# A vision transformer block: last rows, first blocks and second layers rearranged

**Trace summary.** The page is one execution under the profiler, slowest core; times in us unless marked ns, Lnnn a source line. Parts: engine busy times, 40 slices in busy tenths (PEclk is TensorE's granted clock), DMA queues, the critical chain, the costliest instruction groups (busy, mean ns, idle before and its releaser), DMA issues.

```text
span 783.3 us, 18119 instructions
## 1 busy us (share of the span) xinstructions
PE 706.8 (90%) x5542; PEld 427.0 (55%) x5542; DVE 560.8 (72%) x1645; ACT 535.5 (68%) x1654; POOL 425.3 (54%) x474
## 2 busy tenths in 40 slices
PE   5999999999999999998999978569999999999970
PEld 3455655655655556555655545316666556666650
DVE  2576688788788777778788886626778677777760
ACT  1467676576576576676577666229998889998970
POOL 0310100176576575657576677403677767767774
PEclk9999999999999999999999995569999999999995
DMA  9667686566555564544544312396879979979630
GB/s 342 264 247 171 200 215 170 194 209 177 207 191 162 215 227 167 213 156 159 209 176 155 123 31 56 84 217 145 202 192 225 209 192 227 208 188 224 172 88 18
DMA packets 98021, 141.45 MB, mean 181 GB/s; under 512 B 51828, under 2 KB 87797, under 8 KB 93941
## 3 DMA queue, kind: packets, MB, share of 16 engines
q1 hardware_dynamic: 76437, 114.97, 48.6%
q10 hardware_dynamic: 9712, 14.33, 7.9%
q0 software_dynamic: 11776, 11.00, 5.2%
HBM read 123.60 MB, written 18.55 MB: 181 GB/s over the span
## 4 chain that ended last, share of the span: by engine, by line
PE 60%; DVE 17%; DMA 9%; ACT 5%; issue 4%; POOL 2%; SPq 2%; ACTq 0%; POOLq 0%; DVEq 0%
PE psum L476 12%; PE psum L515 6%; PE psum L501 6%; PE psum L612 4%; PE psum L685 4%; PE psum L667 3%; PE psum L697 3%; PE psum L489 3%; DMA out_sorted<-sorted_result,block_rows 3%; PE psum L658 3%; DMA block_pair<-store 3%; POOL out_sorted L1459 2%; PE psum L675 2%; DVE nmax L1207 2%; PE psum L544 2%
## 5 line engine op out<-in xcount | busy, mean ns | idle before, releaser
L1434 POOL DMA_INDIRECT store<-rows_all,row_at x192 | 199.3, 1038 | 61.4 <-issue 59.6
L1459 POOL DMA_INDIRECT out_sorted<-sorted_result,block_rows x176 | 174.1, 989 | 93.8 <-DVE sorted_result L1351 53.0
L476 PE MATMUL psum<-xt,tok_w_sb 128*64 128x392 f32 x768 | 154.1, 511 | 6.7 <-DMA xt<-x_in 6.7
L1446 POOL TENSOR_TENSOR h_store<-hidden_hi,hidden_lo 128x394 f32<-128x394 f32 x32 | 32.8, 1026 | 173.7 <-DVE hidden_lo L1310 129.5
L760 ACT ACTIVATE probs<-psum,nmax 99x197 f32<-99x197 f32 x256 | 107.3, 431 | 9.9 <-DVE nmax L1207 9.8
L870 ACT ACTIVATE pair_gelu<-psum,block_pair 128x128 f32<-128x128 f32 x352 | 98.0, 374 | 18.3 <-PE psum L687 17.0
L1207 DVE TENSOR_REDUCE nmax<-psum 99x2 f32<-99x394 f32 x128 | 69.0, 559 | 30.0 <-PE psum L489 29.6
L501 PEld LDWEIGHTS psum<-mats_sb,probs 99*99 99x99 f32 x512 | 54.1, 173 | 57.0 <-ACT probs L769 35.8
L501 PE MATMUL psum<-mats_sb,probs 99*99 99x99 f32 x512 | 70.2, 272 | 9.1 <-ACT probs L769 8.3
L1327 DVE SCALAR_TENSOR_TENSOR weighted<-psum,b_sb,wb 128x394 f32<-128x394 f32 x64 | 40.2, 628 | 50.9 <-PE psum L667 34.8
L476 PEld LDWEIGHTS psum<-xt,tok_w_sb 128*64 128x64 f32 x768 | 47.9, 137 | 51.7 <-issue 43.3
(11 more groups left out here) (185 smaller groups left out, 1511.2 us busy)
## 6 DMA issues: line engine op xcount, KB each, us to landing
xt<-x_in SPq DMA_DIRECT2D x31, 2352.0 KB, 9.3
block_pair<-store SPq DMA_DIRECT2D x176, 129.5 KB
wb<-w_rows ACTq DMA_DIRECT2D x32, 394.0 KB
block_rows<-store SPq DMA_DIRECT2D x176, 34.0 KB
store<-rows_all,row_at POOLq DMA_INDIRECT x192
out_sorted<-sorted_result,block_rows POOLq DMA_INDIRECT x176
xt<-x_in SPq DMA_DIRECT2D x3, 784.0 KB, 6.4
out_dense<-result ACTq DMA_DIRECT2D x7, 197.0 KB
```

The lines of the kernel that those rows point to most:

```text
L476: last = nc.tensor.matmul(tok_bank[D * half:D * half + D, 0:2 * PATCHES], tok_w_sb[:, c, :], xt[p][:, c, half, :], start=(c == 0), stop=(c ...
L1434: nc.gpsimd.indirect_dma_start(sorted_rows, bass.IndirectOffsetOnAxis(row_at[:, u // BATCH, r:r + 1], 0), rows_all[:, u, m, :], None).then ...
L1459: nc.gpsimd.indirect_dma_start(out_sorted, bass.IndirectOffsetOnAxis(block_rows[s][:, ID:ID + 1].bitcast(u32), 0), sorted_result[s][:, :], ...
```

**Old kernel.**

- time, median of 3 runs (lowest to highest): 784.71 us (784.5 to 788.27)
- profiled execution: its time, its span: 785.18 us, 783.3 us
- TensorE, its weight loads: 706.8 us (90%), 427.0 us (55%)
- VectorE, ScalarE, GpSimd: 560.8 us (72%), 535.5 us (68%), 425.3 us (54%)
- mean granted clock: 0.95
- DMA: 141.45 MB, 181 GB/s

**Computes.**

```python
h = tok(x)                                   # 16x16 patches of 128 images (3,224,224) -> (128,196,64), W and b
h = concatenate([cls_tok, h], axis=1)        # 197 tokens an image, 64 wide
h = h + attn(layernorm(h))                   # q=hn Wq', k=hn Wk', softmax(q k' / 8) hn, one head
h = h + moe(layernorm(h))
def moe(x):                                  # E = 8 experts, top 2, D = 64, H = 128
    xn = layernorm(x) * gamma + beta
    logits = xn @ Wr + br
    top_vals, top_idx = top_k(logits, 2);  w = softmax(top_vals)
    y = 0
    for e in range(8):
        y += (gelu(xn @ W1[e] + b1[e]) @ W2[e] + b2[e]) * w_full[..., e]
    return y
```

**Change tried.** The second layers of a block now hold the gelu output as weights and stream the expert's weights, so that the result has tokens in partitions and needs no turn back and no copy; the bias is added by a product of a column of selectors, broadcast, with a matrix of all biases in two parts. Its two PSUM banks alternate. The blocks lead the dense rounds by two (LEAD) and no longer trail them by four (SKEW); the first two groups are begun before the last steps of the first stage. The last 32 row scatters are issued as 20 and 12 in two steps, not 8 in each of four. The routing of the dense quads begins one step earlier, and SyncE loads the first wb after six blocks. Memory for blocks and wb is laid out anew.

```diff
-    SKEW = 4
+    LEAD = 2
+    LAST_ROUND = TURNS + 2
-        DENSE_START = SPARSE + BATCH + 2
+        DENSE_START = SPARSE + BATCH + 1
+        def weights_piece(u, piece):
+            half, e = piece // 2, E // 2 * (piece % 2)
+            rows = w_rows[E * half + e:E * half + e + E // 2, u, :, :].rearrange("e k n -> e (k n)")
+            return (wb[u % 2][D * half:D * half + D, e:e + E // 2, :], rows.unsqueeze(0).to_broadcast([D, E // 2, T]))
...
                 sp.wait_ge(rows_scattered, 16 * SPARSE * PIECES)
-                sp.wait_ge(pv_done, 2 * NQ)
+                sp.wait_ge(tok_done, NQ)
                 for first in range(0, NB, READ):
+                    if first == READ:
+                        sp.wait_ge(w_saved, 16 * SAVES)
+                        for piece in range(4):
+                            sp.dma_start(*weights_piece(0, piece)).then_inc(wb_loaded[0], 16)
...
                 def turn_blocks(k):
+                    if k == 0:
+                        pe.wait_ge(exp_done, 4 * NQ)
...
                 def pair_second_layers(k):
                     pe.wait_ge(pair_gelu_ready, k + 1)
-                    wait(pe, pair_y_ready, k)
+                    wait(pe, sorted_ready, first_block(k - 1))
                     for n, b in enumerate(group(k)):
                         weights = block_pair[b % SLOTS]
+                        to = pair_y_banks[k % 2][:, n, :]
+                        picked = weights[:, 2 * P + 2:2 * P + 3].to_broadcast([P, P]).bitcast(f32r)
+                        nc.tensor.matmul(to, picked, b2_parts[:, :], start=True, stop=False)
                         for h in range(2):
-                            last = nc.tensor.matmul(pair_y_bank[D * h:D * h + D, n, :],
-                                                    weights[:, P + D * h:P + D * h + D],
-                                                    pair_gelu[k % 2][:, n, h, :], start=True, stop=True)
+                            last = nc.tensor.matmul(to[:, D * h:D * h + D], pair_gelu[k % 2][:, n, h, :],
+                                                    weights[:, P + D * h:P + D * h + D], start=False, stop=(h == 1))
-                def turn_back(k):
...
-                pe.wait_ge(logits_ready, NQ)
-                pe.wait_ge(log2_ready, DENSE)
-                pe.wait_ge(exp_done, 4 * NQ)
-                for r in range(TURNS + SKEW + 4):
-                    k = r - SKEW
+                steps(step, {-1: set_up, 0: banks_free, NQ: lambda: turn_blocks(0)})
+                for r in range(-LEAD, LAST_ROUND + 1):
+                    k = r + LEAD
+                    if r == 0:
+                        pe.wait_ge(logits_ready, NQ)
+                        pe.wait_ge(log2_ready, DENSE)
...
-                def take_pair_y(k):
...
-                steps(step)
+                steps(step, {NQ: lambda: take_turned(0)})
...
-                steps(step, {-1: set_up_attention})
-                for r in range(TURNS + SKEW + 4):
+                def first_blocks():
+                    for begun in range(LEAD):
+                        blocks_of_round(begun - 5, begun)
+
+                steps(step, {-1: set_up_attention, NQ: first_blocks})
+                for r in range(-1, LAST_ROUND + 1):
-                    blocks_of_round(r - SKEW - 4, r - SKEW + 1)
+                    blocks_of_round(r + LEAD - 3, r + LEAD + 1)
...
+                def scattered(u):
+                    last_batch = SPARSE - BATCH
+                    if u <= last_batch:
+                        return PIECES * max(u, 0)
+                    return PIECES * last_batch + 20 if u == last_batch + 1 else PIECES * SPARSE
...
+                    begun, end = scattered(u), scattered(u + 1)
+                    if weighed_phase == 1:
+                        scatter_rows(range(begun, begun + 3))
                         weights_by_token(weighed_batch)
-                        scatter_rows(u)
+                        scatter_rows(range(begun + 3, end))
+                    else:
+                        scatter_rows(range(begun, end))
```

More of the change, by code:

```diff
@@ L105, in vit_block_program @@
         b2_sb = sb("b2_sb", [P, E])
+        b2_rows_sb = sb("b2_rows_sb", [D, P])
+        b2_parts = sb("b2_parts", [P, P], f32r)
+        b2_hi = sb("b2_hi", [D, P], f32r)
         pair_bias = sb("pair_bias", [P, PAIRS, 3])
@@ L109, in vit_block_program @@
         eps2 = sb("eps2", [P, 1])
-        widths = (PAIRS, ROWS_BATCH, SORTED_BATCHES * ROWS_BATCH, PIECES * PIECES, PAIRS, 2, SPARSE * PIECES, PAIRS * PAIRS)
+        widths = (PAIRS, ROWS_BATCH, SORTED_BATCHES * ROWS_BATCH, PIECES * PIECES, PAIRS, 2, SPARSE * PIECES, PAIRS * PAIRS,
+                  PAIRS)
         tables_sb = sb("tables_sb", [P, sum(widths)])
         ends = [sum(widths[:k + 1]) for k in range(len(widths))]
-        pair_key, valid, elsewhere, earlier, region, block_number, token_id, up_to = (
+        pair_key, valid, elsewhere, earlier, region, block_number, token_id, up_to, bias_rows = (
             tables_sb[:, e - w:e] for e, w in zip(ends, widths))
@@ L239, in vit_block_program @@
         TABLE_VEC = 15
+        PAIR_BIASES = 2 * (E - 1) + 1
         def stages(t):
@@ L281, in vit_block_program @@
             rows_flat = rows_all[:, :, :, :].rearrange("p q m r -> p (q m) r")
-        wb = [sb(f"wb{p}", [P, E, T]) for p in range(2)]
+        block_rows = [sb(f"block_rows{s}", [P, ROW]) for s in range(SLOTS)]
+        block_pair = [sb(f"block_pair{s}", [P, PAIR_COLS]) for s in range(SLOTS)]
         gelu = [sb(f"gelu{b}", [P, 2, T]) for b in range(4)]
         weighted = [sb(f"weighted{b}", [P, T]) for b in range(2)]
+        with_lo = [sb(f"with_lo{s}", [P, D]) for s in range(2)]
         result = [sb(f"result{p}", [P, T]) for p in range(2)]
-        block_rows = [sb(f"block_rows{s}", [P, ROW]) for s in range(SLOTS)]
-        block_pair = [sb(f"block_pair{s}", [P, PAIR_COLS]) for s in range(SLOTS)]
+        wb = [sb(f"wb{p}", [P, E, T]) for p in range(2)]
         normed = [sb(f"normed{s}", [P, GROUP, 2, D]) for s in range(2)]
@@ L292, in vit_block_program @@
         pair_gelu = [sb(f"pair_gelu{s}", [P, GROUP, 2, P]) for s in range(2)]
-        pair_y = [sb(f"pair_y{s}", [P, GROUP, P]) for s in range(2)]
-        with_lo = [sb(f"with_lo{s}", [P, D]) for s in range(2)]
         sorted_result = [sb(f"sorted_result{s}", [P, D]) for s in range(SLOTS)]
@@ L299, in vit_block_program @@
         y_bank = banks[2]
-        xT_bank, z_lo_bank, z_hi_bank, pair_y_bank, back_bank = (
+        xT_bank, z_lo_bank, z_hi_bank, *pair_y_banks = (
             bank[:, 0:GROUP * P].rearrange("p (g c) -> p g c", c=P) for bank in banks[3:8])
@@ L365, in _ @@
                         sp.wait_ge(setup_vec, SETUP_ALL)
-                        sp.wait_ge(pair_bias_ready, 4 * (E - 1))
+                        sp.wait_ge(pair_bias_ready, PAIR_BIASES)
                     if 0 <= i < E - 1:
@@ L692, in pair_second_layers @@
                     pe.wait_ge(pair_gelu_ready, k + 1)
-                    wait(pe, pair_y_ready, k)
+                    wait(pe, sorted_ready, first_block(k - 1))
                     for n, b in enumerate(group(k)):
                         weights = block_pair[b % SLOTS]
+                        to = pair_y_banks[k % 2][:, n, :]
+                        picked = weights[:, 2 * P + 2:2 * P + 3].to_broadcast([P, P]).bitcast(f32r)
+                        nc.tensor.matmul(to, picked, b2_parts[:, :], start=True, stop=False)
                         for h in range(2):
-                            last = nc.tensor.matmul(pair_y_bank[D * h:D * h + D, n, :],
-                                                    weights[:, P + D * h:P + D * h + D],
-                                                    pair_gelu[k % 2][:, n, h, :], start=True, stop=True)
+                            last = nc.tensor.matmul(to[:, D * h:D * h + D], pair_gelu[k % 2][:, n, h, :],
+                                                    weights[:, P + D * h:P + D * h + D], start=False, stop=(h == 1))
                     last.then_inc(pair_y_done, 1)
-                def turn_back(k):
[L703 to L707, removed]
-                pe.wait_ge(logits_ready, NQ)
-                pe.wait_ge(log2_ready, DENSE)
-                pe.wait_ge(exp_done, 4 * NQ)
-                pe.wait_ge(h1_ready, NQ)
-                pe.wait_ge(xc2_ready, NQ)
-                for r in range(TURNS + SKEW + 4):
-                    k = r - SKEW
+                steps(step, {-1: set_up, 0: banks_free, NQ: lambda: turn_blocks(0)})
[4 more added lines that the diff above has]
+                        pe.wait_ge(log2_ready, DENSE)
+                        pe.wait_ge(h1_ready, NQ)
+                        pe.wait_ge(xc2_ready, NQ)
                     if 0 <= k - 3 < TURNS:
@@ L719, in _ @@
                         second_layer(r - 2)
-                    if 0 <= k < TURNS:
+                    if 0 < k < TURNS:
                         turn_blocks(k)
```

(81 more changed lines are left out.)

12 lines of the change are left out of this document (5 added, 7 removed).

**Predicted.** The prediction took several engines to bound the dense stage almost at once, TensorE and GpSimd staying close; first output scatter at 516 us, 64 rounds of 3.54 us (227 us) and 2 us for the last landing gave 745 us, range 733 to 760.

**After the run.** Slower: a run takes 4.5% more time than it did.

The changed kernel takes 821.5 us (median of 4 runs, 819.11 to 824.61) against 785.55 us for the kernel before on the same chips: a ratio of 1.0449, 95% interval 1.0419 to 1.0479. It is slower by 36 us. In the profiled execution the span grows from 783.3 to 817.1 us, 33.8 us.

What follows compares the result with a forecast made beforehand.

Steps and rivals of the forecast that it cites:

- the first term: TensorE in the dense rounds: products of the second layers (L697) grow from 39.8 to perhaps 45 us over 180 us.
- the term of the bias: TensorE in the dense rounds: the new bias product adds 15 to 20 us over 180 us.
- The 22.3 us of the turn back: TensorE in the dense rounds: loses the turn back, 22.3 us over 180 us, about balanced by bias and wider loads.
- The limit by GpSimd: Output scatters of the dense stage: about 1.27 us for each of 176 blocks, 223 us; 2.75 scatters or 3.5 us a round.
- The start: Before the dense rounds: first output scatter near 516 us, 21 us earlier than 537.2.
- Three terms: Start: last rows without gaps, about 4 us earlier; dense weights asked for earlier; VectorE's wait for blocks, 6 us late.
- The wait of VectorE for blocks ahead of the last routing: Start of the dense stage: VectorE waits for blocks before the last routing work, put at 6 us late.
- ScalarE's load: ScalarE in the dense rounds: loses the copy of second layers, 41.2 us over 180 us.
- The way the time could end on the other side: TensorE pays 0.25 us more a block: rounds of 4.25 us, 272 us from 516, about 790 us; slower given 0.04.

**Why the prediction was wrong.**

The prediction said 745 us (733 to 760), faster; it came out at 821.5 against 785.6, slower by 4.5%. The sum was: first output scatter at 516 us, 64 rounds of 3.54 us, 2 us for the last landing. In the profiled execution the first output scatter came at 528.2 us, and from there to the end of the span 288.9 us passed and not 229: 12 us of the miss lie ahead of the rounds, 60 in them.

**The main cause: TensorE's cost of the new second layers.** The prediction let the products of the second layers grow from 39.8 to about 45 us over 180 us, added 15 to 20 us for the bias, took 22.3 us off for the turn back, and so kept TensorE's round near its old length. The step that failed is the first term: the products measured 64.5 us, and that for 112 blocks where 132 had passed. The old products loaded 64 columns of the expert's weights and streamed 128; two of them, for the two halves of the output, ran side by side in 0.11 us, 0.22 us a block. The new ones load 128 columns of gelu output, stream 64, fill the whole output and go one by one at 0.11 us, 0.44 us a block. Their streamed columns would allow more: with only 64 of the columns loaded, and the bias product left out, they went one by one in 0.057 us. So the loaded columns set the new price, and the exchange gained nothing from streaming half as many. The Trainium skill has the load in "TensorE: Matmul & The Clock Gate", section "LDWEIGHTS (loading the stationary operand)": a load takes the columns over 1.2 in ns, whatever the depth, which is 107 ns for 128 and 53 for 64; the 0.11 us of the full load and the 0.057 of the half load agree. The Trainium skill's "TensorEngine Tiling (Array Packing)", section "When to Use Tiling", advises, when the right-hand side has 64 columns or fewer, to swap the two operands and to tile the columns of the array, by two at 64. The kernel before had that form, its pairs of products in the trace agree, and the change left it.

Per four rounds (11 blocks) TensorE got 3.1 us more: 2.4 for the second layers of the blocks (44 products at 0.11 us and not 0.055), 0.6 for the dense second layers, which take 0.81 us and not 0.66 since they now follow products of another weight shape, and 0.1 for the bias products, which took the place of the turn back at nearly its price (0.12 us a block for 0.11). The four rounds went from 14.6 to 17.6 us, at a granted clock of 1.00 in both. With the second layers of before put back alone the kernel took 786.5 us; with the new ones put alone into the kernel before it took 820.5 (one run). They are the whole loss. Without the bias product the changed kernel took 798.9 us (one run), in the spans 0.114 us less for each of 176 blocks, or 15 us for the 132 of the prediction's rows: the term of the bias was of the right size. The 22.3 us of the turn back were busy time of its own; what leaves TensorE's chain with it is 0.11 us a block, 14.5 us for 132.

**The limit by GpSimd.** 176 scatters of 1.27 us are 223 us, and the prediction set the round by them and by TensorE at 3.54 us. TensorE needed 3.65 us a round even before (14.6 over four), so there was little to win from relieving ScalarE: with the copies of second layers gone, 40.7 us of busy time, ScalarE only waited longer, 77.0 us for the turned blocks.

**The start.** The first output scatter was put at 516 us and came at 528.2. Three terms were wrong. The row scatters were to end 4 us earlier and ended 1.9 us later: GpSimd had issued them nearly without gaps before, so bunching the last 32 saved 2.0 us (45.1 for 47.1), and they began at 454.4 us and not at 450.6. The wait of VectorE for blocks ahead of the last routing was put at 6 us; the last routing weights came at 519.3 us, 13.3 later than before. And the blocks after the sixth stood behind 1.6 MB of dense weights, so that TensorE waited until 522.3 us for a third group: the pair weights of its last block took 8.2 us from issue to landing.

Repairing these one by one didn't help. With the second layers of before and the row scatters spread again the last attention step ended 7 us earlier, and the kernel took 790.7 us; VectorE then stood 8.0 us for the first block. With the blocks begun after the last steps too, and the dense weights loaded later, it took 789.7 us, with a wait of 9.5 us for a block inside the first rounds. From 510 to 520 us the DMA engines' share is at 1.0 or above in the kernel before and in the changed one, and the granted clock is 0.50 (the level of 1.2 GHz) in both: every order needs the first blocks and the first dense weights out of the same few microseconds after the rows are out.

**The gain of the new order.** With the old second layers it was nil (ratio 1.0022, interval 0.9984 to 1.0059), though its first output scatter came 6.7 us earlier. Late loads took part of that: with a quarter of the dense weights' bytes from the third dense quad on, it took 776.3 us and the kernel before, with as few bytes, 778.2. Their last scatters begin at the same 768.2 us. The rest is TensorE: the kernel before starts its dense rounds at 506.4 us while no block is there, and the new order starts them at 524 to 528 us, with the blocks (518.7 with the first blocks begun after the last steps). It moves work from the end of the stage to its start, where TensorE now waits, and the two cancel. This last is read from the traces; no run separates it.

**What was right.** ScalarE's load fell as said. The way the time could end on the other side was named as it happened, TensorE paying 0.25 us more a block with rounds of 4.25 us and 790 us; it was 0.27 us a block, 4.4 us a round, from a later start, and 821.5 us. It got a chance of 0.04, though no row of before had a product that loads 128 columns and streams 64. The nearest was the turn back, a product that loads 128 and streams 128: at its 0.11 us, four of them would be 0.44 us a block, and the old ones took 0.22.

**What to carry to other kernels.**

Count the columns that a product loads as well as those that it streams: exchanging the operands to save a transposition pays only if the loaded side doesn't become the wide one. Look also at whether two products for two halves of the output start together in the trace, and whether the new form still lets them. When TensorE has no idle time, a copy that is taken from another engine brings nothing, and a product that is put in its place is paid in full. Before work is moved ahead of a barrier, ask what lands there first: the earlier start is worth only what the loads behind the barrier allow.

**What the runs showed of the hardware.**

Two products with 64 weight columns each, for the lower and the upper 64 partitions of the output, start together: in the kernel before a pair passed every 0.11 us. A product with 128 weight columns took 0.11 us alone, with 64 streamed columns as with 128, and one with 64 weight columns and 64 streamed 0.057.

Changing the shape of the weights from one product to the next costs some 0.15 us. The first bias product (128 rows, 128 columns) after the dense first layers (64 rows, 128 columns) took 0.26 us and the next ones 0.12; with half loads (64 columns) between them every one took 0.26; and the untouched dense second layers (64 columns) went from 0.66 to 0.81 us when full loads came to stand ahead of them. What in the array makes it, no run shows.

Loads of a block's 130 KB of pair weights, which land in about 2.6 us by the median of the changed kernel, took up to 6.8 us in the chain of the kernel before, beside the loads of dense weights, and a round then lasted 5.2 us; at the start of the changed kernel's rounds one took 8.2 us.
